# Spreads of four expert pairs read from SBUF rows, a thirteenth weight slot, and two edits of order in an attention and expert block on eight cores

## The chip, the cores and the metric

The kernel runs on all eight cores of one Trainium2 chip, in one launch. Each core computes 512 of the 4096 tokens, and the cores exchange nothing. The metric is the device time of the slowest core in microseconds, the median over runs; lower is better.

## The reference

All sums are in float32. `x` has 4 sequences of 1024 tokens with 128 features. Cut to what matters:

```python
Q, K, V = x @ W1 + b1, x @ W2 + b2, x @ W3 + b3
attn = softmax(Q @ K.T / sqrt(128))                 # over the 1024 tokens of a sequence
x = layernorm(x + (attn @ V) @ W4 + b4)             # "x1" below

scores = sigmoid(x @ gate_w.T)                      # 64 experts in 8 groups
sc = scores + gate_bias                             # the 4 groups with the best two-sums stay,
tidx = top_k(masked(sc), 8)                         # and of these the 8 best experts
tw = 2.5 * scores[tidx] / sum(scores[tidx])         # w_dense: zero for all other experts

for e in range(64):                                 # expert e, hidden size 64
    y += w_dense[:, e] * ((silu(x @ We_gate[e]) * (x @ We_up[e])) @ We_down[e])
shared = (silu(x @ Ws_gate) * (x @ Ws_up)) @ Ws_down
x = layernorm(x + y + shared)
```

## The kernel before

A core first does attention for its own 512 tokens against the 1024 of its sequence, then the first layernorm, whose result `x1` is kept turned (features on the partitions). Every expert is computed for every token and scaled by its weight, which is zero for most. The 64 experts are taken as 32 pairs, q = 1 to 32: two experts of 64 hidden units fill the 128 partitions. For each pair TensorE makes a gate product, an up product and a down product, each as three matmuls (lines 232 to 234), since a float32 operand is split into a high and a low part: ScalarE copies the high part (line 697 is the copy helper), VectorE or POOL subtracts to get the low part. The engines run programs written out by hand; semaphores join them, and each engine keeps its written order.

Weights. SP loads the raw weights of two pairs at once ("group", 384 KB) into one of RAW = 12 slots (`load_group`, line 377). ScalarE copies the high part out (`split_group`) and POOL writes the low part over the raw weights (`rest_of_group`, line 865). A later group takes the slot of group g - 12, once TensorE has finished that group's down products (semaphore `dn_ps`). There are 16 groups; the last four are loaded between the spreads, behind pairs 8, 12, 16 and 18 (`LOADS_BEHIND`).

Routing. VectorE computes the weights of the 64 experts for its tokens, TensorE turns them, and VectorE copies them into `w_rows` (line 1196): 64 partitions, one for each expert, with 512 tokens (2 KB) in each. A pair's weights have to stand in all 64 partitions of each expert's hidden units ("spread"). For pairs 1 to 4 (`KEPT`) TensorE spreads them with a matmul. For pairs 5 to 32 DMAs do it: SP stores `w_rows` to `w_scratch` in DRAM (line 390), waits for it, and then issues two DMAs for each pair (`load_spread`, line 383), each of which reads one row of `w_scratch` 64 times and writes it to 64 partitions of `w_spread`. There are eight slots for pairs in `w_spread`; from pair 13 on a spread waits until the pair eight before it has been used.

A pair in the long last part goes like this. TensorE makes the gate product eight pairs ahead; ScalarE applies silu (`silu(q)`, line 789). For most pairs (`weighted_on_pool`) POOL multiplies that by the spread (`weigh`, line 912), and VectorE multiplies the up product by the result (line 1173). For pairs 5, 8, 11 and so on VectorE multiplies by silu (line 1163) and then by the spread (line 1177). The product stays in PSUM; ScalarE copies its high part (`split_hidden`), VectorE makes the low part (`rest_of_hidden`, line 1182), and TensorE adds the down product into one PSUM bank. The bank of a pair's up product is free for the pair four later when its low part is made, so a late spread stops TensorE about four pairs on. VectorE makes the product of pair q ahead of the low part of pair q - 1.

The first layernorm works in halves of two token tiles. VectorE takes the mean and variance, POOL raises the variance to the power -1/2 (`root`, line 869), VectorE makes both tiles of `x1` (`normalise`, line 1020), TensorE turns them (`turn_x1`, line 516), ScalarE copies the high part and VectorE subtracts (`turned_x1_lo`, line 1024). The routing starts from there.

Of the kernel before, what the change touches and what calls it, by code (L numbers as in the profile page):

```python
# [16 lines left out]
ALU = mybir.AluOpType  # L17
ACT = mybir.ActivationFunctionType
# [4 lines left out]
HALF = 512  # L23
# [5 lines left out]
GONE = -3e38  # L29

OWN_HI = 4
RAW = 12
KEPT = 4
SILUS = 12
HID = 5
# [3 lines left out]

LEAD = 8  # L40
LAG = 4
LOADS_BEHIND = (8, 12, 16, 18)
REST_BEHIND = (7, 10, 12, 13, 16, 19, 22)


# [25 lines left out]
def block_kernel(nc, x, first_in, then_in, w_pairs, w_scratch, out):  # L71
    S, D = x.shape
    E = 2 * w_pairs.shape[1]
    F = P // 2
# [14 lines left out]
    with ctx:  # L89
# [106 lines left out]
        sem = {}  # L196
        for name in (
            "first_in", "then_in", "x_own_in", "x_other_in", "out_done",
            "idle_dve", "const_dve", "spreads", "exp_loaded", "xT_ps", "xT_hi_sb", "xT_lo_sb", "qk_ps", "shift_ps", "vo_ps", "qk_hi_sb", "qk_lo_sb",
            "a_bias_sb", "shift_sum_sb", "shift_sb", "wvo_sb", "brow_sb", "xb_sb", "xv_hi_sb", "xv_lo_sb",  # L200
            "a_ps", "a_hi_sb", "a_lo_sb", "score_ps", "max_sb", "probs_sb", "pT_ps", "pT_hi_sb", "pT_lo_sb",
            "pv_ps", "oT_sb", "proj_ps", "inv_sb", "res_sb", "bn_sb", "mv_sb", "ve_sb", "rstd_sb", "x1_sb", "x1T_ps", "x1T_hi_sb", "x1T_lo_sb",
            "gw_hi_sb", "gw_lo_sb", "logit_ps", "exp_sb", "routing", "w_ready", "wT_ps", "wT_hi_sb", "wT_lo_sb", "rows_sb", "rows_out", "ident_two_sb", "chooser_sb", "spread_ps",
            "shared_hi_sb", "shared_lo_sb", "w_hi_sb", "w_lo_sb", "shared_down_sb", "shared_ps", "gate_ps", "up_ps", "shared_silu_sb", "silu_sb", "up_sb", "gated_pool", "weighted_sb", "late_gated_sb", "hid_sb", "hid_hi_sb",
            "hid_lo_sb", "x1T_sum_sb", "dn_ps", "yT_sb", "yt_ps", "bn2_sb", "mv2_sb", "eps_sb", "sqrt_loaded", "std2_sb", "rstd2_sb", "shift2_sb", "y_act", "y_dve", "held",
        ):
            sem[name] = ctx.enter_context(nc.semaphore(name))
# [5 lines left out]
        def cols(bank, t):  # L213
            return ps[:, bank, t * P:(t + 1) * P]
# [4 lines left out]
        def x_res(j):  # L219

            return cols(PV[min(j, 2)], max(j, 2))
# [50 lines left out]
        def spread_slot(q):  # L272

            return (q - KEPT - 1) % SPREADS

        def spread_landed(q):

            return sem[f"spread_in{spread_slot(q)}"], 32 * ((q - KEPT - 1) // SPREADS + 1)
# [85 lines left out]
        @block.sync  # L364
        def _(sp):
            def load_x(h, name):
                sp.dma_start(x_tok[:, NT * h:NT * (h + 1), :], x[h * HALF:(h + 1) * HALF, :].rearrange("(p t) d -> p t d", t=NT)).then_inc(sem[name], 16)

            sp.dma_start(first[:, :], first_in).then_inc(sem["first_in"], 16)
            load_x(0, "x_own_in")  # L370
            load_x(1, "x_other_in")
            sp.dma_start(then[:, :], then_in).then_inc(sem["then_in"], 16)

            def load_group(g):
                if g >= RAW:
                    sp.wait_ge(sem["dn_ps"], 2 * (g - RAW) + 2 + 1)
                sp.dma_start(w_raw[:, g % RAW, :, :], w_pairs[:, 2 * g:2 * g + 2, :]).then_inc(sem[f"w_in{g}"], 16)

            def load_spread(q):
                if q > KEPT + SPREADS:  # L380
                    sp.wait_ge(*spread_free(q - SPREADS))
                for k in range(2):
                    sp.dma_start(w_spread[k * F:(k + 1) * F, spread_slot(q), :],
                                 w_scratch[2 * (q - 1) + k:2 * (q - 1) + k + 1, :].to_broadcast([F, HALF])).then_inc(spread_landed(q)[0], 16)

            for g in range(RAW):
                load_group(g)

            sp.wait_ge(sem["rows_sb"], 1)
            sp.dma_start(w_scratch, w_rows[:, :]).then_inc(sem["rows_out"], 16)  # L390
            sp.wait_ge(sem["rows_out"], 16)
            for q in range(KEPT + 1, PAIRS + 1):
                load_spread(q)
                if q in LOADS_BEHIND:
                    load_group(RAW + LOADS_BEHIND.index(q))

            for h in range(2):
                sp.wait_ge(sem["y_act"], count(2 * (h + 1), norm_on_scalar))
                sp.wait_ge(sem["y_dve"], count(2 * (h + 1), lambda j: not norm_on_scalar(j)))
                sp.dma_start(out.rearrange("(p t) d -> p t d", t=NT)[:, 2 * h:2 * h + 2, :], y_out[:, 2 * h:2 * h + 2, :]).then_inc(sem["out_done"], 16)  # L400
            sp.wait_ge(sem["out_done"], 32)
# [3 lines left out]
        def _(pe):  # L405
# [103 lines left out]
                    mm.then_inc(sem["proj_ps"], 1)  # L509

            def turn_x1(h):
                pe.wait_ge(sem["x1_sb"], 2 * (h + 1))
                if h:
                    pe.wait_ge(sem["x1T_lo_sb"], 1)
                for t in range(2 * h, 2 * h + 2):
                    mm = nc.tensor.transpose(cols(X1_TURN, t), x1[:, t, :], ident)
                mm.then_inc(sem["x1T_ps"], 1)

# [176 lines left out]
        def _(act):  # L695
            def copy(to, of, **more):
                return nc.scalar.activation(to, of, ACT.Copy, **more)  # L697
# [15 lines left out]
            def split_group(g):  # L713
                act.wait_ge(sem[f"w_in{g}"], 16)
                copy(split_slot(g)[0], w_raw[:, g % RAW, :, :]).then_inc(sem["w_hi_sb"], 1)
# [26 lines left out]
            def out_turned(n):  # L742
                act.wait_ge(sem["pv_ps"], n + 1)
                copy(oT[:, n, :], ps[:, PV[n], 0:2 * P]).then_inc(sem["oT_sb"], 1)

            def turned_x1(h):
                act.wait_ge(sem["x1T_ps"], h + 1)
                copy(part(x1T_hi, h), part(ps[:, X1_TURN, :], h)).then_inc(sem["x1T_hi_sb"], 1)
# [21 lines left out]
            copy(shared_hi[:, :], shared_raw).then_inc(sem["shared_hi_sb"], 1)  # L770
            for g in range(3, SPLIT + 1):
                split_group(g)
            out_turned(2)
            turned_x1(0)
            exp_logits(0)
            act.wait_ge(sem["shared_lo_sb"], 1)
            copy(shared_hi[0:F, P:2 * P], shared_raw[F:P, P:2 * P]).then_inc(sem["shared_down_sb"], 1)
            turned_x1(1)
            exp_logits(1)

# [4 lines left out]
            def silu(q):  # L785
                act.wait_ge(sem["gate_ps"], q)
                if q - SILUS > KEPT:
                    act.wait_ge(*silu_free(q - SILUS))
                nc.scalar.activation(silu_of(q), ps[:, gate_bank(q), :], ACT.Silu).then_inc(sem["silu_sb"], 1)  # L789
# [5 lines left out]
            def split_hidden(q):  # L795
                act.wait_ge(*hidden_done(q))
                if q >= HID:
                    act.wait_ge(sem["dn_ps"], q - HID + 1)
                copy(hid_hi[units(q), hid_slot(q), :], hidden_of(q)).then_inc(sem["hid_hi_sb"], 1)
# [24 lines left out]
            split_hidden(3)  # L824
            silu(14)
            split_group(9)
            silu(15)
            split_hidden(4)
            split_hidden(5)
            silu(16)  # L830
            split_hidden(6)
# [102 lines left out]
        def _(ve):  # L934
# [56 lines left out]
            def inverse(m):  # L991
                two = slice(2 * m, 2 * m + 2)
                ve.wait_ge(sem["probs_sb"], 2 * m + 2)
                v.reciprocal(inv_sum[:, two], row_sum[:, two]).then_inc(sem["inv_sb"], 1)
# [17 lines left out]
            def variances(h):  # L1012
                two = slice(2 * h, 2 * h + 2)
                ve.wait_ge(sem["mv_sb"], 2 * h + 2)
                v.tensor_scalar(var_eps[:, two], mv[:, two, 1], EPS, None, ALU.add).then_inc(sem["ve_sb"], 1)

            def normalise(h):
                ve.wait_ge(sem["rstd_sb"], h + 1)
                for j in range(2 * h, 2 * h + 2):
                    v.tensor_scalar(x1[:, j, :], x_res(j), mv[:, j, 0:1], rstd[:, j:j + 1], ALU.subtract, ALU.mult).then_inc(sem["x1_sb"], 1)  # L1020

            def turned_x1_lo(h):
                ve.wait_ge(sem["x1T_hi_sb"], h + 1)
# [17 lines left out]
            def one_more(h):  # L1041
                two = slice(2 * h, 2 * h + 2)
                ve.wait_ge(sem["exp_sb"], h + 1)
                step(v.tensor_scalar(exp_neg[:, two, :], exp_neg[:, two, :], 1.0, None, ALU.add))

            def sigmoid(tiles):
                before()
                step(v.reciprocal(sig[:, tiles, :], exp_neg[:, tiles, :]))
# [82 lines left out]
            stats(1)  # L1131
            moments(1)
            variances(0)
            inverse(1)
            normalise(0)
            turned_x1_lo(0)
# [4 lines left out]
            moments(2)  # L1141
            moments(3)
            variances(1)
            one_more(0)
            sigmoid(slice(0, 1))
            normalise(1)
            sigmoid(slice(1, 2))
            turned_x1_lo(1)
            add_bias(0)
# [170 lines left out]
```

## Time and profile before

| | us |
|---|---|
| median of 3 runs | 111.75 (111.0 to 112.71) |
| the profiled execution, its own time | 112.68 |
| its span, first to last instruction, slowest core (core 4) | 110.9 |
| spans of the eight cores | 108.9 to 110.9 |

The span lies 1.8 us below the time of its own execution: what comes before the first and after the last instruction isn't in it. All times of rows are from the start of the span of core 4. The busy time of an engine is the time in which it worked; "SPq" is the time in which SP issued DMAs, whose transfers then run by themselves on 16 DMA engines, in the order of issue.

### The profile page before, as it was taken

The page shows a single profiled execution, that of the slowest core. Times are in us where ns is not written, and L with a number is a line of the kernel's source. Part 1 is how long each engine was busy: PE and PEld are TensorE (multiplying, and loading weights), DVE is VectorE, ACT ScalarE, POOL GpSimd, SP SyncE. Part 2 cuts the span into 40 slices and gives each one's busy share as a digit, 9 for nine tenths or more (in the row PEclk, how much of TensorE's full clock was granted, in tenths as well). Part 3 has the DMA queues.
Part 4 walks back from the last instruction along what each step waited for, and adds up shares of the span by engine and source line. Part 5 has one row for each costly group of instructions (what it writes and reads, how often), then busy time and mean ns, then how long its engine had stood idle before and what let it go on. Part 6 is the DMA issues. An engine that isn't in the chain of part 4 may idle for free.

```text
span 110.9 us, 1723 instructions; the slowest of 8 cores (108.9 to 110.9 us)
## 1 busy us (share of the span) xinstructions
PE 100.2 (90%) x516; PEld 80.6 (73%) x516; DVE 83.8 (76%) x228; ACT 72.2 (65%) x132; POOL 67.3 (61%) x53
## 2 busy tenths in 40 slices
PE   5878997999989989999899599999999999999940
PEld 2666877997769848877577388888888888888840
DVE  1377949775779889989775495899676687999681
ACT  5181899997317998988576389388755462445631
POOL 0044693079970033999790999997899999900000
PEclk9999999999999999999999999999999999999997
DMA  3999999800000000018999999999994414000002
GB/s 83 188 249 270 327 315 330 313 35 3 3 0 6 0 0 0 6 41 170 157 236 257 209 242 241 231 229 236 269 245 148 168 58 140 0 0 0 0 0 95
DMA packets 7737, 15.25 MB, mean 138 GB/s; under 512 B 1264, under 2 KB 1648, under 8 KB 7728
## 3 DMA queue, kind: packets, MB, share of 16 engines
q1 hardware_dynamic: 7728, 15.15, 53.6%
q8 instruction: 4, 0.07, 0.2%
q14 instruction: 5, 0.04, 0.1%
HBM read 14.75 MB, written 0.39 MB: 137 GB/s over the span
## 4 chain that ended last, share of the span: by engine, by line
PE 56%; DMA 14%; ACT 9%; DVE 7%; POOL 6%; SPq 3%; issue 2%; DVEq 0%; POOLq 0%
PE ps L232 17%; PE ps L234 16%; PE ps L233 16%; DMA w_raw<-w_pairs 8%; DMA w_spread<-w_scratch 6%; POOL w_lo L865 3%; PE ps L487 2%; ACT gated L735 2%; ACT gated L789 2%; PE ps L477 2%; ACT gated L697 1%; POOL rstd L869 1%; POOL act_g L912 1%; ACT L789 1%; DVE gated L981 1%
## 5 line engine op out<-in xcount | busy, mean ns | idle before, releaser
L697 ACT ACTIVATE hid_hi<-ps 128x512 fp32r<-128x512 f32 (+2 forms) x36 | 20.8, 585 | 13.0 <-DVE ps L1173 7.3
L912 POOL TENSOR_TENSOR act_g<-act_g,w_spread 128x512 f32<-128x512 f32 x20 | 25.5, 1304 | 4.6 <-DMA w_spread<-w_scratch 4.6
L865 POOL TENSOR_TENSOR w_lo<-w_raw,shared_room 128x768 fp32r<-128x768 f32 x12 | 22.1, 1850 | 8.0 <-DVE masked L1089 8.0
L234 PE MATMUL ps<-x1T_hi,w_lo 128*128 128x512 f32 (+1 forms) x70 | 26.2, 375 | 0.0
L789 ACT ACTIVATE act_g<-ps 128x512 f32<-128x512 f32 x28 | 16.5, 600 | 8.4 <-PE ps L234 7.8
L1182 DVE TENSOR_TENSOR hid_lo<-ps,hid_hi 128x512 fp32r<-128x512 f32 x31 | 21.1, 683 | 0.5 <-ACT hid_hi L697 0.5
L232 PE MATMUL ps<-x1T_hi,shared_room 128*128 128x512 f32 (+1 forms) x49 | 19.4, 396 | 1.3 <-DVE hid_lo L1182 1.3
L233 PE MATMUL ps<-x1T_lo,shared_room 128*128 128x512 f32 (+1 forms) x49 | 19.1, 390 | 0.0
L1173 DVE TENSOR_TENSOR ps<-act_g,ps 128x512 f32<-128x512 f32 x19 | 13.2, 692 | 7.7 <-POOL act_g L912 5.9
L234 PEld LDWEIGHTS ps<-x1T_hi,w_lo 128*128 128x128 f32 x70 | 13.1, 188 | 2.6
L232 PEld LDWEIGHTS ps<-x1T_hi,shared_room 128*128 128x128 f32 x49 | 9.2, 188 | 4.1 <-DVE hid_lo L1182 2.2
L234 PE MATMUL ps<-hid_hi,w_lo 128*128 128x512 f32 x31 | 12.2, 393 | 0.0
L865 POOL TENSOR_TENSOR w_lo<-w_raw,w_hi 128x768 fp32r<-128x768 f32 x4 | 7.3, 1836 | 7.4 <-ACT w_hi L697 7.4
L233 PEld LDWEIGHTS ps<-x1T_lo,shared_room 128*128 128x128 f32 x49 | 9.2, 189 | 2.0
L697 ACT ACTIVATE shared_room<-w_raw 128x768 fp32r<-128x768 f32 x12 | 9.9, 844 | 0.0
L232 PE MATMUL ps<-hid_hi,shared_room 128*128 128x512 f32 x23 | 9.1, 394 | 0.0
L233 PE MATMUL ps<-hid_lo,shared_room 128*128 128x512 f32 x23 | 9.0, 392 | 0.0
L232 PE MATMUL ps<-x1T_hi,w_hi 128*128 128x512 f32 (+1 forms) x21 | 7.7, 365 | 0.4 <-ACT gated L789 0.4
L233 PE MATMUL ps<-x1T_lo,w_hi 128*128 128x512 f32 (+1 forms) x21 | 7.2, 341 | 0.0
L865 POOL TENSOR_TENSOR shared_room<-x_tok,shared_room 128x512 fp32r<-128x512 f32 x2 | 2.6, 1278 | 7.1 <-ACT shared_room L697 7.1
L234 PEld LDWEIGHTS ps<-hid_hi,w_lo 128*128 128x128 f32 x31 | 5.8, 188 | 1.3
L1163 DVE TENSOR_TENSOR ps<-act_g,ps 128x512 f32<-128x512 f32 x8 | 5.5, 689 | 1.6 <-PE ps L234 1.5
(185 smaller groups left out, 209.6 us busy)
## 6 DMA issues: line engine op xcount, KB each, us to landing
w_spread<-w_scratch SPq DMA_DIRECT2D x56, 128.0 KB, 5.6
w_raw<-w_pairs SPq DMA_DIRECT2D x16, 384.0 KB, 10.6
x_tok<-x SPq DMA_DIRECT2D x2, 256.0 KB, 4.0
then<-then_in SPq DMA_DIRECT2D x1, 384.0 KB, 6.0
out<-x_tok SPq DMA_DIRECT2D x2, 128.0 KB, 1.7
first<-first_in SPq DMA_DIRECT2D x1, 194.0 KB, 2.5
w_scratch<-w_rows SPq DMA_DIRECT2D x1, 128.0 KB, 2.3
```

Of the source, the lines that this page charges most:

```text
L232: nc.tensor.matmul(to, lhs[0], rhs[0], start=start, stop=False)
L233: nc.tensor.matmul(to, lhs[0], rhs[1], start=False, stop=False)
L234: return nc.tensor.matmul(to, lhs[1], rhs[0], start=False, stop=stop)
L477: mm = nc.tensor.transpose(cols(TURN[j] + h, t), probs[:, j, k * P:(k + 1) * P], ident)
L487: nc.tensor.matmul(ps[:, PV[j], 0:2 * P], xv_hi[:, k, :], pT[j][:, k, :, :].rearrange("p s d -> p (s d)"), start=(k == 0), stop=False)
L697: return nc.scalar.activation(to, of, ACT.Copy, **more)
L789: nc.scalar.activation(silu_of(q), ps[:, gate_bank(q), :], ACT.Silu).then_inc(sem["silu_sb"], 1)
L865: return nc.gpsimd.tensor_tensor(to, a, hi.bitcast(F32), ALU.subtract)
L912: nc.gpsimd.tensor_tensor(silu_of(q), silu_of(q), w_spread[:, spread_slot(q), :], ALU.mult).then_inc(sem["weighted_sb"], 1)
L1163: v.tensor_tensor(hidden_of(q), silu_of(q), hidden_of(q), ALU.mult).then_inc(sem["late_gated_sb"], 1)
L1173: v.tensor_tensor(hidden_of(q), silu_of(q), hidden_of(q), ALU.mult).then_inc(sem["hid_sb"], 1)
L1182: v.tensor_tensor(to, hidden_of(q), hid_hi[units(q), hid_slot(q), :].bitcast(F32), ALU.subtract).then_inc(sem["hid_lo_sb"], 1)
```

## The change

There are four edits. The number of raw weight slots goes from 12 to 13, so the load of group 12 stands with the first twelve and no longer behind pair 8. The spreads of pairs 5 to 8 read their rows from `w_rows` in SBUF, each row lying in one partition, and no longer from `w_scratch`; the wait for the store to DRAM moves from before pair 5 to before pair 9. On ScalarE the copy of pair 4's product stands before silu of pair 15. And of each half of `x1` VectorE makes only the even tile; for the odd one it subtracts the mean as soon as the variances are out, and ScalarE multiplies by the scale. In the second half the even tile also moves ahead of the first reciprocal of the routing.

```diff
-RAW = 12
+RAW = 13
...
-LOADS_BEHIND = (8, 12, 16, 18)
+FROM_ROWS = 8
+LOADS_BEHIND = (12, 16, 18)
...
                 for k in range(2):
-                    sp.dma_start(w_spread[k * F:(k + 1) * F, spread_slot(q), :],
-                                 w_scratch[2 * (q - 1) + k:2 * (q - 1) + k + 1, :].to_broadcast([F, HALF])).then_inc(spread_landed(q)[0], 16)
+                    row = 2 * (q - 1) + k
+                    if q <= FROM_ROWS:
+                        weights_of = w_rows[row:row + 1, :].unsqueeze(1).to_broadcast([1, F, HALF])
+                    else:
+                        weights_of = w_scratch[row:row + 1, :].to_broadcast([F, HALF])
+                    sp.dma_start(w_spread[k * F:(k + 1) * F, spread_slot(q), :], weights_of).then_inc(spread_landed(q)[0], 16)
...
             sp.dma_start(w_scratch, w_rows[:, :]).then_inc(sem["rows_out"], 16)
-            sp.wait_ge(sem["rows_out"], 16)
             for q in range(KEPT + 1, PAIRS + 1):
+                if q == FROM_ROWS + 1:
+                    sp.wait_ge(sem["rows_out"], 16)
                 load_spread(q)
...
             def turn_x1(h):
-                pe.wait_ge(sem["x1_sb"], 2 * (h + 1))
+                pe.wait_ge(sem["x1_sb"], h + 1)
...
+                    if t % 2:
+                        pe.wait_ge(sem["x1_act_sb"], h + 1)
...
+            def scaled_x1(h):
+                act.wait_ge(sem["centred_sb"], h + 1)
+                act.wait_ge(sem["rstd_sb"], h + 1)
+                j = 2 * h + 1
+                nc.scalar.activation(x1[:, j, :], x1[:, j, :], ACT.Identity, scale=rstd[:, j:j + 1]).then_inc(sem["x1_act_sb"], 1)
...
+            split_hidden(4)
             silu(15)
-            split_hidden(4)
...
+            def centre(h):
+                j = 2 * h + 1
+                v.tensor_scalar(x1[:, j, :], x_res(j), mv[:, j, 0:1], None, ALU.subtract).then_inc(sem["centred_sb"], 1)
...
             variances(1)
+            centre(1)
             one_more(0)
+            normalise(1)
             sigmoid(slice(0, 1))
-            normalise(1)
             sigmoid(slice(1, 2))
```

Line numbers of the changed kernel are higher, by up to 22. In the rows below "x12" is a count of like instructions in a row.

On SP, from the loads of the raw weights to the loads behind pair 12, before:

```order
L377 DMA w_raw<-w_pairs 128x768 x12
L390 DMA w_scratch<-w_rows 64x512
L383 DMA w_spread<-w_scratch 64x512 x8
L377 DMA w_raw<-w_pairs 128x768
L383 DMA w_spread<-w_scratch 64x512 x8
L377 DMA w_raw<-w_pairs 128x768
```

and now:

```order
L378 DMA w_raw<-w_pairs 128x768 x13
L395 DMA w_scratch<-w_rows 64x512
L389 DMA w_spread<-w_rows 64x1x512 x8
L389 DMA w_spread<-w_scratch 64x512 x8
L378 DMA w_raw<-w_pairs 128x768
```

The first eight spread DMAs have `w_rows` as their source, and the load that stood behind them is the thirteenth at the start.

On ScalarE, around the copies of the products of pairs 3 to 5 (`hid_hi`) and silu of pairs 14 and 15 (`act_g`), before:

```order
L697 ACTIVATE hid_hi<-ps 128x512
L789 ACTIVATE act_g<-ps 128x512
L697 ACTIVATE shared_room<-w_raw 128x768
L789 ACTIVATE act_g<-ps 128x512
L697 ACTIVATE hid_hi<-ps 128x512 x2
```

and now:

```order
L705 ACTIVATE hid_hi<-ps 128x512
L805 ACTIVATE act_g<-ps 128x512
L705 ACTIVATE shared_room<-w_raw 128x768
L705 ACTIVATE hid_hi<-ps 128x512
L805 ACTIVATE act_g<-ps 128x512
L705 ACTIVATE hid_hi<-ps 128x512
```

Of the two copies behind silu of pair 15 the first, that of pair 4, now stands ahead of it.

On VectorE, from the variances of the second half of `x1` to the low part of the turned half, before (`sig` is the reciprocal of the sigmoid, one tile of tokens in each):

```order
L1015 TENSOR_SCALAR var_eps<-mv 128x2
L1044 TENSOR_SCALAR exp_neg<-exp_neg 128x128
L1048 RECIPROCAL sig<-exp_neg 128x64
L1020 TENSOR_SCALAR x<-ps,mv,rstd 128x128 x2
L1048 RECIPROCAL sig<-exp_neg 128x64
L1024 TENSOR_TENSOR x1T_lo<-ps,x1T_hi 128x256
```

and now:

```order
L1031 TENSOR_SCALAR var_eps<-mv 128x2
L1040 TENSOR_SCALAR x<-ps,mv 128x128
L1064 TENSOR_SCALAR exp_neg<-exp_neg 128x128
L1036 TENSOR_SCALAR x<-ps,mv,rstd 128x128
L1068 RECIPROCAL sig<-exp_neg 128x64 x2
L1044 TENSOR_TENSOR x1T_lo<-ps,x1T_hi 128x256
```

One of the two tiles is made without the scale and ahead of the power, and both reciprocals stand behind the other.

## Rows read from the trace of the kernel before

**Rows 1.** The page's head: span, and TensorE's busy time.
```profile
span 110.9 us, 1723 instructions; the slowest of 8 cores (108.9 to 110.9 us)
...
PE 100.2 (90%) x516; PEld 80.6 (73%) x516; DVE 83.8 (76%) x228; ACT 72.2 (65%) x132; POOL 67.3 (61%) x53
```

**Rows 2.** Busy time by stage; two short stretches around the SBUF stores.
```profile
core 4: us, PE busy (x) PEld busy (x) DVE busy (x) ACT busy (x) POOL busy (x), PEclk, DMA share, GB/s
23.00:32.00 9.00, 8.33 (x64) 7.01 (x62) 6.23 (x23) 4.91 (x10) 8.79 (x8) 1.00 0.01 4
...
53.30:64.00 10.70, 8.93 (x37) 6.39 (x36) 6.83 (x11) 5.94 (x11) 7.31 (x6) 1.00 0.98 214
64.00:104.50 40.50, 40.50 (x180) 32.97 (x179) 33.34 (x55) 25.26 (x44) 31.76 (x23) 1.00 0.60 149
104.50:111.00 6.50, 2.19 (x20) 2.00 (x18) 3.39 (x16) 1.74 (x6) 0.00 (x0) 0.91 0.12 40
...
47.00:47.80 0.80, 0.80 (x6) 0.60 (x5) 0.54 (x2) 0.78 (x2) 0.80 (x2) 1.00 0.77 164
108.90:110.10 1.20, 0.00 (x0) 0.00 (x0) 0.00 (x0) 0.00 (x0) 0.00 (x0) 0.87 0.62 219
```

**Rows 3.** The chain of waits around pair 9: start, duration, what.
```profile
54.31 6.60 DMA w_spread<-w_scratch
61.03 1.30 POOL act_g L912
...
63.78 0.50 PE ps L232
```

**Rows 4.** Timeline of POOL before pair 9: start, duration, line, operation, idle before.
```profile
53.91 2.54 POOL L912 TENSOR_TENSOR act_g<-act_g,w_spread 128x512 f32<-128x512 f32 x2 [0.79 <-DMA w_spread<-w_scratch]
56.41 1.85 POOL L865 TENSOR_TENSOR w_lo<-w_raw,shared_room 128x768 fp32r<-128x768 f32 x1
61.03 2.52 POOL L912 TENSOR_TENSOR act_g<-act_g,w_spread 128x512 f32<-128x512 f32 x2 [2.77 <-DMA w_spread<-w_scratch]
```

**Rows 5.** Timeline of SP, from the store of the rows on.
```profile
45.91 0.51 SPq L390 DMA_DIRECT2D w_scratch<-w_rows  x1
...
48.21 4.93 SPq L383 DMA_DIRECT2D w_spread<-w_scratch  x8
...
53.19 0.58 SPq L377 DMA_DIRECT2D w_raw<-w_pairs  x1
```

**Rows 6.** The spreads' view by tile: issue to landing.
```profile
DMA to landing us min/median/max: 2.9/5.6/9.2
```

**Rows 7.** Timeline around the second half of x1: POOL, VectorE, ScalarE.
```profile
30.20 0.70 POOL L869 TENSOR_TENSOR rstd<-var_eps,minus_half 128x2 f32<-128x2 f32 x1
...
30.94 0.73 DVE L1020 TENSOR_SCALAR x<-ps,mv,rstd 128x128 f32<-128x128 f32 x2
31.58 0.54 DVE L1048 RECIPROCAL sig<-exp_neg 128x64 f32<-128x64 f32 x1
32.61 0.42 DVE L1024 TENSOR_TENSOR x1T_lo<-ps,x1T_hi 128x256 fp32r<-128x256 f32 x1 [0.49 <-ACT x1T_hi L697]
...
33.99 0.28 ACT L752 ACTIVATE exp_neg<-ps 128x128 f32<-128x128 f32 x1 [1.41 <-PE ps L234]
```

**Rows 8.** Timeline around part 4: ScalarE, VectorE, TensorE.
```profile
52.58 0.60 ACT L789 ACTIVATE act_g<-ps 128x512 f32<-128x512 f32 x1 [0.48 <-PE ps L234]
...
53.07 1.08 ACT L697 ACTIVATE hid_hi<-ps 128x512 fp32r<-128x512 f32 x2
...
53.70 1.29 DVE L1182 TENSOR_TENSOR hid_lo<-ps,hid_hi 128x512 fp32r<-128x512 f32 x2 [0.47 <-ACT hid_hi L697]
...
54.44 0.50 PE L232 MATMUL ps<-hid_hi,w_hi 128*128 128x512 f32 x1 [0.50 <-DVE hid_lo L1182]
```

**Rows 9.** The page's DMA issues: both stores from SBUF, count, KB, us to landing.
```profile
out<-x_tok SPq DMA_DIRECT2D x2, 128.0 KB, 1.7
...
w_scratch<-w_rows SPq DMA_DIRECT2D x1, 128.0 KB, 2.3
```

More of the change, by code:

```diff
@@ L201, in block_kernel @@
             "a_ps", "a_hi_sb", "a_lo_sb", "score_ps", "max_sb", "probs_sb", "pT_ps", "pT_hi_sb", "pT_lo_sb",
-            "pv_ps", "oT_sb", "proj_ps", "inv_sb", "res_sb", "bn_sb", "mv_sb", "ve_sb", "rstd_sb", "x1_sb", "x1T_ps", "x1T_hi_sb", "x1T_lo_sb",
+            "pv_ps", "oT_sb", "proj_ps", "inv_sb", "res_sb", "bn_sb", "mv_sb", "ve_sb", "rstd_sb", "x1_sb", "centred_sb", "x1_act_sb", "x1T_ps", "x1T_hi_sb", "x1T_lo_sb",
             "gw_hi_sb", "gw_lo_sb", "logit_ps", "exp_sb", "routing", "w_ready", "wT_ps", "wT_hi_sb", "wT_lo_sb", "rows_sb", "rows_out", "ident_two_sb", "chooser_sb", "spread_ps",
@@ L772, in _ @@
                 split_group(g)
+            scaled_x1(0)
             out_turned(2)
@@ L777, in _ @@
             copy(shared_hi[0:F, P:2 * P], shared_raw[F:P, P:2 * P]).then_inc(sem["shared_down_sb"], 1)
+            scaled_x1(1)
             turned_x1(1)
@@ L1018, in normalise @@
                 ve.wait_ge(sem["rstd_sb"], h + 1)
-                for j in range(2 * h, 2 * h + 2):
-                    v.tensor_scalar(x1[:, j, :], x_res(j), mv[:, j, 0:1], rstd[:, j:j + 1], ALU.subtract, ALU.mult).then_inc(sem["x1_sb"], 1)
+                j = 2 * h
+                v.tensor_scalar(x1[:, j, :], x_res(j), mv[:, j, 0:1], rstd[:, j:j + 1], ALU.subtract, ALU.mult).then_inc(sem["x1_sb"], 1)
+            def centre(h):
+                j = 2 * h + 1
+                v.tensor_scalar(x1[:, j, :], x_res(j), mv[:, j, 0:1], None, ALU.subtract).then_inc(sem["centred_sb"], 1)
             def turned_x1_lo(h):
@@ L1133, in _ @@
             variances(0)
+            centre(0)
             inverse(1)
```

## The prediction, made before the changed kernel was run

> **What bounds the kernel now.** I read the page's head first: TensorE is busy for 100.2 of 110.9 us [rows 1], so a gain has to come from one of its few gaps, and a loss from a new one. The table of stages says where they are: from 64.0 to 104.5 TensorE has no idle time at all (180 matmuls, 0.225 us each), while between 53.3 and 64.0 it misses 1.77 us, and there the DMA engines are 98% busy at 214 GB/s [rows 2]. The chain of waits crosses that stretch through a transfer: the spread of pair 9 takes 6.60 us, the multiply on POOL starts at 61.03 when it lands, and TensorE resumes at 63.78 [rows 3]. POOL sat 2.77 us for that same transfer [rows 4]. The DMA queue itself shows why it is late: the store of the rows to DRAM goes out at 45.91, nothing follows until its completion lets SP go on at 48.21, then eight spreads take 4.93 us of issuing (0.62 each), then a weight load of 384 KB goes ahead of pair 9 [rows 5]. From issue to landing a spread takes 2.9 us at best [rows 6].
>
> **The change, part by part.** Times are those of the profiled execution: 112.68 us, span 110.9, so 1.8 around it. The median of the runs shown is 111.75, 0.93 lower; I carry the difference over to it.
>
> *x1's odd tile on ScalarE.* Today VectorE makes both tiles of a half in 0.73 us after POOL's power operation of 0.70 [rows 7]. Now it subtracts the mean of the odd tile while POOL works, and after the power makes one tile (0.37) beside a ScalarE operation on 128x128, for which the row is 0.28. So x1 is complete 0.36 sooner. VectorE now has both reciprocals (0.54 each) behind its tile, ending near 32.2 as neighbours overlap by 0.1 (31.58 against 30.94 + 0.73); the subtraction that started at 32.61 can start at 32.3. I take 0.3 us for the second half; in the first half POOL's splits decide when the next power runs, so nothing. Bounds: a loss of 0.1 if ScalarE's operation and its semaphore follow instead of running beside, a gain of 0.36. TensorE's new wait holds back one transpose and what is behind it, in the same stretch; on ScalarE the operation stands ahead of copies that wait for TensorE in any case.
>
> *Part 4 copied sooner.* Now the copy of pair 4 waits behind silu(15), which sat 0.48 us for TensorE's gate 15; VectorE then idles 0.47, and TensorE 0.50 at 54.44 [rows 8]. With the copy first I take back 0.45. It delays silu(15) by one copy, which POOL needs only ten pairs later, so there is no price.
>
> *Thirteenth slot.* One load of 384 KB leaves the queue between pairs 8 and 9 and joins the twelve at the start, behind all of them; the DMA engines are 1% busy from 23 to 32 us [rows 2], which hides it (1.1 us at 353 GB/s if they were not). What it frees is 0.58 us of SP and about 1.8 us of transfer at 214 GB/s ahead of pair 9.
>
> *Spreads of pairs 5 to 8 from the rows.* This takes away the wait for the store: they are issued from 46.1 on, 1.8 us sooner. The wait stands before pair 9 now, at about 51, when the store has long landed; behind it queue all later spreads, and it costs nothing. But each of the eight copies reads one row of 2 KB, which lies in one partition, 64 times (131,072 bytes). No transfer of this trace reads a single partition. From below: if the source does not matter, a copy moves at the 353 GB/s of the final store, 0.37 us, less than SP's 0.62 for issuing. From above: the two stores are the only transfers that read from SBUF, 128 KB each [rows 9]. The final store reads 128 partitions and moved 219 GB/s at a share of 0.62, that is 353 while busy, 22.1 per engine. The store of the rows reads 64 partitions and moved 164 at 0.77: 213 while busy, 13.3 per engine [rows 2]. If the rate simply went with partitions, one would give 3.3 GB/s, 39 us a copy. I take a reading between, as it explains the two rows best: at half the partitions two engines share the path that one had before, and the path carries 2 x 13.3 = 26.6 GB/s. Sixteen engines that all read one partition share one such path: 131,072 / 26,600 = 4.93 us a copy, 39.4 for eight, eight times SP's pace.
>
> The Trainium skill, "SBUF — State Buffer", section "Door 1: The DMA port swizzle", has the rule behind this: a DMA's rate goes by how many of 16 ports its partitions reach, 27.6 GB/s measured for partitions 0..3. The two stores agree in direction (213 against 353 GB/s). By its figure a copy is 4.75 us by estimate and the sum comes out 1.4 us lower.
>
> *The sum.* Rows ready 0.3 sooner. The store's data moved from 47.0 to 47.8 and SP went on at 48.21, so 0.4 from last byte to semaphore. The first copy then moves from 47.45, the eighth is through at 47.45 + 39.4 = 86.85. Engines take their work in order, so pair 9's two spreads from DRAM come behind it: 2 x 0.37, landed at 88.0. POOL's multiply of pair 9 starts then instead of at 61.03: +27.0. All behind it keeps its order and its durations, and TensorE already runs without a gap there, so nothing is caught up. The gain on part 4 and the shorter queue vanish in this wait. One thing is late besides: TensorE waits some 8 us between pairs (2 x 4.93 less its nine matmuls, 2.0) where it hardly waits now. Its granted clock is 1.00 until 104.5 and 0.91 in the last stage, where it is mostly idle [rows 2]; if it drops from 2.4 to 1.2 GHz in those waits, the first matmuls after pair 9 cost 0.225 more each, 4 us if seventeen do. I take 1, between 0 and 4. Together +28.0: 138.9 of span, 140.7 for the profiled execution, **139.8 us** on the median.
>
> **The rivals.** *First, the source does not matter* (not slower). Copies go at SP's pace, pair 9 is issued at about 51.1 and lands before POOL has finished the split ahead of it, at 57.5 (56.41 + 1.85 less the 0.79 that POOL waited for pair 6 [rows 4]). The 2.77 us of POOL and the gap at TensorE, 1.26 of 1.77, go; with 0.45 and 0.3 that is 2.0 us, 109.8. For it: a DRAM row read 64 times over moves at 214 GB/s [rows 2], so the repeating alone does no great harm. Against it: the two stores' rates. It decides while a copy takes less than about 1.5 us: pair 9 then lands at 47.45 + 8 x 1.5 + 0.74 + 0.4 = 60.6, as late as today. The Trainium skill, "DMA: Bandwidth & Descriptors", section "Where 436 GB/s comes from", speaks for it: SBUF to SBUF is bound by the fabric at 435 GB/s, HBM traffic by about 358. No run here shows an SBUF to SBUF copy yet; by that rule the time is this rival's.
>
> *Second, the path is wider or two are used at once* (pairs 5 and 6 lie in other partitions than 7 and 8): 53 GB/s, 2.46 us a copy, 19.7 in all. Pair 9 lands at 68.3, +7.3: 119.0. Against it: engines take copies in the order of issue.
>
> *Third, the rate goes with partitions*: 39 us a copy, 315 in all, over 400 us. Against it: this would put one partition at a seventh of what a single engine moves.
>
> **How the numbers follow.** A difference of 2%, 2.2 us, is about what a measurement of this kernel can tell from no change. Forecast 0.71; first rival 0.21 (its 2.0 us lie just inside the bound: 0.12 the same, 0.09 faster); second 0.06; third 0.02. Slower: 0.71 + 0.06 + 0.02 = 0.79. The forecast's own range is 132 to 150: 22.1 GB/s, what one engine moves, gives 5.93 us a copy and 147.8; a path an eighth wider and no loss of clock gives 134; the clock adds up to 3. To leave out no more than 2 in 10 the range must also take in the second rival and most of the first: 110 to 150.
>
> **What would show it.** Right: copies from the rows land at steps of about 5 us, the eighth near 87; DMA engines busy at some 27 GB/s from 47.5 to 87; TensorE waiting for some 4 us for pair 5 and for about 8 us for each of pairs 6, 7 and 8; pair 9's multiply near 88; the stretch behind it as long as now. The x1 step: reciprocals behind one tile of 0.37 and w_rows ready near 45.6. Wrong: landings at 2 to 4 us from issue and TensorE without a gap at 62. If the steps are near 2.5 us the path was mis-sized; if TensorE idles at copies that have landed, the cause is another.

## The result, and the profile after

The changed kernel takes 139.08 us (median of 4 runs, 138.36 to 139.32); the kernel before took 111.87 beside it (4 runs, 111.0 to 112.71). The ratio is 1.245, with a 95% interval from 1.236 to 1.255: slower by a quarter. The profiled execution took 139.32 us, with a span of 137.5 on core 0, 26.6 longer than the span of before [rows 1].

On the chips of the experiments below, most runs of every kernel had some cores at a granted clock near 0.83, so these experiments are compared by runs without such cores ("undisturbed"), and by the spans of single cores at a clock above 0.95 where there are few such runs (for far_rows and the two-pair kernels, whose own waits lower the clock, by the runs that are left).

The page's head, and from its slices TensorE's busy tenths, its granted clock and what the DMA engines moved (40 slices of 3.4 us):

```profile
span 137.5 us, 1727 instructions; the slowest of 8 cores (133.8 to 137.5 us)
...
PE 109.2 (79%) x516; PEld 87.9 (64%) x516; DVE 84.5 (61%) x228; ACT 74.0 (54%) x134; POOL 67.6 (49%) x53
...
PE   6999999998989995079000084999999999999980
...
PEclk9999999999999999856855555569999999999997
...
GB/s 92 240 281 305 332 302 264 2 0 7 0 0 0 51 27 25 26 27 28 46 27 27 27 38 183 204 257 185 258 216 233 222 173 92 152 8 0 0 0 76
```

One hole is new. From slice 14 on, at 48 us, the DMA engines move some 27 GB/s for ten slices (46 and 38 in two of them); in that time TensorE falls idle twice, and its clock falls to half. In front of the hole and behind it the digits are 9 as before. SP's timeline shows what fills it:

```profile
45.31 0.52 SPq L395 DMA_DIRECT2D w_scratch<-w_rows  x1
45.87 26.95 SPq L389 DMA_DIRECT2D w_spread<-w_rows  x8
72.86 13.41 SPq L389 DMA_DIRECT2D w_spread<-w_scratch  x8
```

In before eight spreads took SP 4.93 us [rows 5]; the eight that read `w_rows` take 26.95, and the eight behind them, which read DRAM, 13.41. The busy times by stage (core 0, columns as in [rows 2]):

```profile
47.80:50.00 2.20, 2.20 (x11) 1.46 (x9) 2.13 (x4) 2.18 (x4) 2.20 (x2) 1.00 0.91 27
73.00:78.00 5.00, 0.00 (x0) 0.00 (x0) 0.00 (x0) 0.00 (x0) 1.03 (x1) 0.50 0.90 27
75.00:88.00 13.00, 6.57 (x15) 4.71 (x16) 4.59 (x8) 3.84 (x7) 5.82 (x5) 0.50 0.74 94
88.00:92.00 4.00, 4.00 (x11) 3.15 (x10) 3.88 (x7) 2.69 (x5) 3.93 (x3) 0.53 0.94 260
92.00:131.00 39.00, 39.00 (x172) 31.76 (x171) 30.14 (x49) 22.69 (x39) 28.25 (x21) 1.00 0.51 141
```

From 47.8 on and still at 78 the DMA engines are nine tenths busy and move 27 GB/s in all. "Busy" says nothing of the rate here: before's DMA engines, 98% busy, moved 214 [rows 2]. From 92 to 131 TensorE has no idle time, as from 64.0 to 104.5 in before [rows 2].

Where the spreads land is read from the engines that wait for them. VectorE weights pairs 5 and 8, POOL pairs 6, 7 and 9. VectorE:

```profile
57.97 0.70 DVE L1199 TENSOR_TENSOR ps<-w_spread,ps 128x512 f32<-128x512 f32 x1 [5.95 <-DMA w_spread<-w_rows]
58.58 1.45 DVE L1204 TENSOR_TENSOR hid_lo<-ps,hid_hi 128x512 fp32r<-128x512 f32 x2
68.54 0.70 DVE L1195 TENSOR_TENSOR ps<-act_g,ps 128x512 f32<-128x512 f32 x1 [8.51 <-POOL act_g L928]
78.34 0.70 DVE L1195 TENSOR_TENSOR ps<-act_g,ps 128x512 f32<-128x512 f32 x1 [9.11 <-POOL act_g L928]
78.94 0.68 DVE L1204 TENSOR_TENSOR hid_lo<-ps,hid_hi 128x512 fp32r<-128x512 f32 x1
...
84.30 0.70 DVE L1199 TENSOR_TENSOR ps<-w_spread,ps 128x512 f32<-128x512 f32 x1 [4.07 <-DMA w_spread<-w_rows]
84.90 0.68 DVE L1204 TENSOR_TENSOR hid_lo<-ps,hid_hi 128x512 fp32r<-128x512 f32 x1
```

POOL (these rows answer to [rows 4]):

```profile
67.17 1.26 POOL L928 TENSOR_TENSOR act_g<-act_g,w_spread 128x512 f32<-128x512 f32 x1 [14.65 <-DMA w_spread<-w_rows]
76.97 1.26 POOL L928 TENSOR_TENSOR act_g<-act_g,w_spread 128x512 f32<-128x512 f32 x1 [8.54 <-DMA w_spread<-w_rows]
...
85.19 2.58 POOL L928 TENSOR_TENSOR act_g<-act_g,w_spread 128x512 f32<-128x512 f32 x2 [5.19 <-DMA w_spread<-w_scratch]
```

Pairs 5, 6, 7, 8 and 9 are weighted at 57.97, 67.17, 76.97, 84.30 and 85.19. TensorE pays for it in three waits:

```profile
59.32 0.80 PE L233 MATMUL ps<-hid_hi,w_hi 128*128 128x512 f32 x1 [5.98 <-DVE hid_lo L1204]
...
79.68 0.79 PE L233 MATMUL ps<-x1T_hi,shared_room 128*128 128x512 f32 x1 [14.26 <-DVE hid_lo L1204]
...
85.64 0.80 PE L233 MATMUL ps<-x1T_hi,shared_room 128*128 128x512 f32 x1 [1.76 <-DVE hid_lo L1204]
```

That is 22.0 us. All three are ended by a low part from VectorE. Read with VectorE's rows: the products of pairs 5, 6, 7 and 8 start at 57.97, 68.54, 78.34 and 84.30, but the low part of pair 6 stands behind the product of pair 7 (78.94), and that of pair 7 behind the product of pair 8 (84.90). So one late spread holds two pairs. The chain of waits follows it back to SP (this answers to [rows 3]):

```profile
49.03 4.85 SPq L389
...
53.92 4.85 SPq L389
...
58.81 4.85 SPq L389
...
67.84 16.36 DMA w_spread<-w_rows
...
84.30 0.70 DVE ps L1199
85.00 0.60 DVE hid_lo L1204
...
85.64 0.80 PE ps L233
86.44 0.43 PE ps L234
...
91.56 0.39 PE ps L234
91.95 0.23 PE ps L235
```

It runs through pair 8 on VectorE, not through pair 9 on POOL as in before. And it shows the price of the clock: from 85.64 to 91.95 fourteen matmuls take 6.31 us, 0.43 each but the first, where 0.23 is the rate behind them. In before the first took 0.50 [rows 3], and with thirteen of 0.23 that is 3.5 us: the clock costs 2.8. It happens at a granted clock of 0.50 to 0.53, which is 1.2 of 2.4 GHz, after TensorE had been idle in most of the time from 53 on.

One part of the change is seen apart from all this, the step in `x1` on VectorE (it answers to [rows 7]):

```profile
30.65 0.41 DVE L1036 TENSOR_SCALAR x<-ps,mv,rstd 128x128 f32<-128x128 f32 x1 [0.43 <-POOL rstd L885]
30.98 1.13 DVE L1068 RECIPROCAL sig<-exp_neg 128x64 f32<-128x64 f32 x2
32.02 0.41 DVE L1044 TENSOR_TENSOR x1T_lo<-ps,x1T_hi 128x256 fp32r<-128x256 f32 x1
```

One tile of 0.41 us, both reciprocals behind it, and the subtraction 1.37 us behind the start of the tile (core 4 has the same 1.37). In before it came 1.67 behind (30.94 to 32.61 [rows 7]; 1.68 on core 0).

### The profile page after: what moved, and what is told of

It is laid out like the page before. It is cut to its first block, busy times and chain, and to the rows that moved or that the text cites. A ratio compares the mean times of both kernels' runs of the same rounds, so it can differ in the third digit from the quotient of the medians.

```text
span 137.5 us, 1727 instructions; the slowest of 8 cores (133.8 to 137.5 us)
## 1 busy us (share of the span) xinstructions
PE 109.2 (79%) x516; PEld 87.9 (64%) x516; DVE 84.5 (61%) x228; ACT 74.0 (54%) x134; POOL 67.6 (49%) x53
## 4 chain that ended last, share of the span: by engine, by line
PE 51%; SPq 16%; DMA 15%; DVE 6%; ACT 5%; POOL 4%; issue 2%; DVEq 0%; POOLq 0%
SPq L389 16%; PE ps L233 15%; PE ps L234 14%; PE ps L235 14%; DMA w_spread<-w_rows 12%; DMA x_tok<-x 3%; POOL w_lo L881 3%; PE ps L483 3%; PE ps L493 2%; ACT gated L805 2%; PE ps L414 1%; ACT gated L705 1%; POOL rstd L885 1%; ACT L805 1%; DVE sig L1068 1%
## 5 line engine op out<-in xcount | busy, mean ns | idle before, releaser
L233 PE MATMUL ps<-x1T_hi,shared_room 128*128 128x512 f32 (+1 forms) x49 | 21.6, 441 | 16.0 <-DVE hid_lo L1204 16.0
L235 PE MATMUL ps<-x1T_hi,w_lo 128*128 128x512 f32 (+1 forms) x70 | 28.1, 401 | 0.0
L233 PEld LDWEIGHTS ps<-x1T_hi,shared_room 128*128 128x128 f32 x49 | 10.4, 212 | 19.5 <-DVE hid_lo L1204 17.2
L234 PE MATMUL ps<-x1T_lo,shared_room 128*128 128x512 f32 (+1 forms) x49 | 21.2, 432 | 0.0
L235 PEld LDWEIGHTS ps<-x1T_hi,w_lo 128*128 128x128 f32 x70 | 14.4, 206 | 3.1
L235 PE MATMUL ps<-hid_hi,w_lo 128*128 128x512 f32 x31 | 12.9, 416 | 0.0
L234 PEld LDWEIGHTS ps<-x1T_lo,shared_room 128*128 128x128 f32 x49 | 10.6, 215 | 2.4
L1199 DVE TENSOR_TENSOR ps<-w_spread,ps 128x512 f32<-128x512 f32 x8 | 5.6, 696 | 10.2 <-DMA w_spread<-w_rows 10.0
L233 PE MATMUL ps<-hid_hi,w_hi 128*128 128x512 f32 x8 | 4.2, 531 | 6.0 <-DVE hid_lo L1204 6.0
L235 PEld LDWEIGHTS ps<-hid_hi,w_lo 128*128 128x128 f32 x31 | 6.3, 202 | 1.5
## 6 DMA issues: line engine op xcount, KB each, us to landing
w_spread<-w_rows SPq DMA_DIRECT2D x8, 128.0 KB, 16.9
```

The source lines that it names most:

```text
L233: nc.tensor.matmul(to, lhs[0], rhs[0], start=start, stop=False)
L234: nc.tensor.matmul(to, lhs[0], rhs[1], start=False, stop=False)
L235: return nc.tensor.matmul(to, lhs[1], rhs[0], start=False, stop=stop)
L1199: v.tensor_tensor(hidden_of(q), w_spread[:, spread_slot(q), :], hidden_of(q), ALU.mult).then_inc(sem["hid_sb"], 1)
```

## The experiments

The theory: all the loss is that a copy from one row of `w_rows` draws on one path of SBUF, which carries 27 GB/s whatever the number of DMA engines. Its rivals: a copy from SBUF to SBUF is slow as such; the repeated reading of one source is slow; one of the other three edits has a part in it.

**The rows from DRAM again, all else as changed.**

```diff
-FROM_ROWS = 8
+FROM_ROWS = 4
```

> The changed kernel with all spreads from DRAM again (the wait for the store stands before pair 5), the three other edits kept. Theory A (the copies that read one partition take about 4.9 us each and bring the whole loss) and theory B (any copy from SBUF to SBUF is that slow) both expect the loss gone: about 109.8 us, 1.8% under the kernel before. Theory C (another of the edits brings the loss, such as the odd tile on ScalarE or the order of the copies) expects more than 130 us.

Measured: 110.42 and 110.48 us in its two undisturbed runs, spans of undisturbed cores 108.2 (median of 34) against 109.1 for before (44). The loss is gone, so the source of those eight copies makes all of it, and what is left of the change beats both kernels by a little. On POOL of this kernel, around pair 9:

```profile
53.41 2.55 POOL L928 TENSOR_TENSOR act_g<-act_g,w_spread 128x512 f32<-128x512 f32 x2 [0.86 <-DMA w_spread<-w_scratch]
55.92 1.85 POOL L881 TENSOR_TENSOR w_lo<-w_raw,shared_room 128x768 fp32r<-128x768 f32 x1
57.71 2.56 POOL L928 TENSOR_TENSOR act_g<-act_g,w_spread 128x512 f32<-128x512 f32 x2
```

Pair 9 has no wait at all now, where it waited 2.77 us [rows 4].

> The kernel of from_dram once more, since there its fast runs (110.42 and 110.48 us) had none of the kernel before beside them. Theory A: the loss is gone, and the three other edits give 1 to 2% against the kernel before: ratio 0.98 to 0.99. If the other edits give nothing, the ratio is 1.00.

> The kernel of from_dram a third time, for an interval: the spans of its undisturbed cores had a median of 108.2 us in both earlier jobs, those of the kernel before 109.1. Theory A: a ratio near 0.99, with the loss gone; the kernel that beats both.

The repeats gave 111.14, and 111.36 and 110.57; spans 108.3 (40 cores) and 108.3 (42), against 109.15 (60 cores) and 109.15 (54). The five undisturbed runs have a median of 110.57, the six of before seen in all (111.0, 111.62, 111.75, 111.99, 112.71, 113.49) of 111.87, or of 111.75 without the last, which lies apart. So this version is faster by about 1%, 0.85 us by the spans. These runs are too few for an interval on the times; the sign rests on the spans, which gave it on two chips and in all three comparisons.

**A source of 64 partitions.** The copy keeps its size and both its ends in SBUF, but it reads all 64 rows of `w_rows`, each from its own partition, in place of one row 64 times. Pairs 5 to 8 are then scaled by the weights of other experts.

```diff
-weights_of = w_rows[row:row + 1, :].unsqueeze(1).to_broadcast([1, F, HALF])
+weights_of = w_rows[:, :]
```

> The changed kernel, but each of the eight copies reads all 64 rows of w_rows, one from each partition, in place of one row 64 times; so pairs 5 to 8 are scaled by other experts' weights. Bytes, destination, number of DMAs and place in the queue stay. Theory A (what costs is that one partition is read) expects the pace of the rows' store, 213 GB/s or 0.62 us a copy, which is SP's own pace: 109 to 111 us, no wait at pair 9. Theory B (SBUF to SBUF is slow as such) expects copies of about 4.9 us and 139 us as measured.

From the page's DMA issues (count, KB, us to landing):

```profile
w_spread<-w_rows SPq DMA_DIRECT2D x8, 128.0 KB, 2.4
```

2.4 us against 16.9 in the changed kernel, and spans of 108.0 (14 undisturbed cores). SBUF to SBUF is not slow as such: that rival falls. Against the rows from DRAM a source that costs nothing is worth little: 108.0 against 108.2, less than these spans can tell apart, as those of single cores scatter by 0.6 us.

**Two pairs from the rows.** Four copies, half the dose.

```diff
-FROM_ROWS = 8
+FROM_ROWS = 6
```

> The changed kernel with pairs 5 and 6 alone read from the rows in SBUF, four copies in place of eight. Theory A: four copies of 4.85 us fewer, six DRAM spreads ahead of pair 9 in their place at about 0.5 us each, POOL's multiply of pair 9 near 71 in place of 85.2: 124 us, between 121 and 127. If the loss were a fixed price of switching the source it would stay at 139 us.

The three runs have a median of 135.19 us; the two undisturbed cores of the profiled one have spans of 123.8 and 125.5. It was run again:

> The kernel of two_pairs once more, whose first runs were disturbed on all but two cores (123.8 and 125.5 us of span there). Theory A as before: four copies of 4.85 us instead of eight, 121 to 127 us.

126.66 us and 134.74; the first, undisturbed, has spans of 123.0 to 124.9. POOL of this kernel:

```profile
66.90 2.48 POOL L928 TENSOR_TENSOR act_g<-act_g,w_spread 128x512 f32<-128x512 f32 x2 [14.83 <-DMA w_spread<-w_rows]
...
71.11 2.51 POOL L928 TENSOR_TENSOR act_g<-act_g,w_spread 128x512 f32<-128x512 f32 x2
```

Pair 9 is multiplied at 71.11, as expected. The time is 2.7 us above the number expected and inside its range. From 110.57 with no copy to 126.66 with four and 139.08 with eight: 4.0 and then 3.1 us a copy. One part of the first step is paid once and not for each copy: here too fourteen matmuls behind the last wait run at half clock (70.83 to 77.17 us), which costs 2.8 as in the changed kernel. Without it the first four copies cost 3.3 each.

**The path by itself.** The kernel before, with DMAs of 128 KB from `x_tok` in SBUF to a DRAM buffer of their own, issued and awaited one after the other while SP has nothing to do. Each takes 64 rows of 2 KB from a few partitions (first partition, step, count).

```diff
+PROBES = ((8, 1, 1), (8, 1, 4), (8, 4, 4))
...
+            for n, (first_row, step, rows) in enumerate(PROBES):
+                source = x_tok[first_row:first_row + step * (rows - 1) + 1:step, 0:NT, :].rearrange("p t d -> p (t d)").unsqueeze(1).to_broadcast([rows, F // rows, HALF])
+                sp.dma_start(probe_out.rearrange("(a b) s -> a b s", a=rows), source).then_inc(sem[f"probe{n}"], 16)
+                sp.wait_ge(sem[f"probe{n}"], 16)
```

> The kernel before with three more DMAs in the idle stretch ahead of the routing, one after the other, each 64 pieces of 2 KB (128 KB) from the tokens in SBUF to DRAM: from partition 8 alone, 64 times; from partitions 8, 9, 10, 11, 16 times each; from partitions 8, 12, 16, 20, 16 times each. They add work and change no output. With about 1.7 us of issue and landing around the data: the first takes 4.9 + 1.7 = 6.6 us if reading is what limits. The second takes 6.6 again if neighbours share one path, and about 3.2 if each partition has its own (four engines at 22 GB/s). The third takes about 3.2 in both cases. If writing to SBUF were the cause in the changed kernel, the first would take about 2.3 us like the store of the rows.

Stretches within the three transfers (an undisturbed core; columns as in [rows 2], the last two are DMA share and GB/s):

```profile
25.50:27.50 2.00, 1.83 (x14) 1.29 (x13) 0.81 (x4) 1.24 (x3) 1.90 (x2) 1.00 0.88 28
31.40:36.00 4.60, 4.29 (x33) 4.05 (x34) 3.85 (x17) 2.61 (x5) 1.06 (x1) 1.00 0.25 29
38.10:39.30 1.20, 1.20 (x6) 0.76 (x4) 0.87 (x10) 1.15 (x3) 0.00 (x0) 1.00 0.26 102
```

Partition 8 alone: 28 GB/s with all 16 engines busy. Partitions 8 to 11: 29 with a quarter of them busy. Partitions 8, 12, 16 and 20: 102, with the same quarter. So neither the destination (here DRAM) nor the number of engines sets the rate, and four neighbours share one path. The repeating is in all three, and the third runs at 102: the rival of repeated reading falls too. The second run of this kind:

```diff
-PROBES = ((8, 1, 1), (8, 1, 4), (8, 4, 4))
+PROBES = ((0, 32, 4), (0, 1, 16), (0, 8, 16), (0, 1, 64))
```

> The kernel before with four more DMAs of 128 KB from the tokens in SBUF to DRAM in the idle stretch: from partitions 0, 32, 64, 96 (16 times each); from 0 to 15 (4 times each); from 0, 8, 16 and so on to 120 (4 times each); from 0 to 63 (once each). Theory A with one path of 27 GB/s for each group of four neighbours: the first has four engines at 22 to 25 GB/s, 1.3 to 1.5 us of data; the second four paths, 108 GB/s, 1.2 us; the third sixteen paths, 0.4 us; the last as the rows' store, 213 GB/s, 0.62 us. The Trainium skill, SBUF — State Buffer, section Door 1: The DMA port swizzle, joins partitions 32 apart to one port: by it the first has two ports and takes 2.4 us of data, and the third eight, 0.62 us.

```profile
24.90:27.10 2.20, 1.96 (x15) 1.43 (x15) 1.13 (x5) 1.54 (x3) 2.09 (x3) 1.00 0.24 51
29.30:30.00 0.70, 0.70 (x8) 0.70 (x7) 0.63 (x4) 0.42 (x2) 0.59 (x2) 1.00 0.94 111
32.00:32.70 0.70, 0.47 (x5) 0.27 (x3) 0.57 (x2) 0.09 (x1) 0.20 (x1) 1.00 0.56 187
34.30:34.90 0.60, 0.60 (x7) 0.60 (x6) 0.53 (x4) 0.60 (x1) 0.00 (x0) 1.00 0.82 188
```

Partitions 0 to 15 are four groups of neighbours and move 111 GB/s, 28 for each group. But 0, 32, 64 and 96, four groups as well, move only 51: two paths, where a path for each group of neighbours would give some 102 as in the first probe. That reading, one of the two in the expectation, falls. The Trainium skill, "SBUF — State Buffer", section "Door 1: The DMA port swizzle", says that a partition and the one 32 above it lie on one port, and the one 64 above on another: the trace agrees with 51. The last two transfers, over sixteen groups (0, 8 and so on to 120) and over partitions 0 to 63, move 187 and 188 GB/s, in stretches too short to read a rate to better than a fifth. At 187 for 0.70 us the third has moved its 128 KB; with a path for each of its sixteen groups it would have needed some 0.4, so it too speaks for shared paths.

**Copies whose rows lie apart.** The eight copies read rows 0, 4, 8 and so on to 28, each in another group of neighbours, so that each has a path of its own. Pairs 5 to 8 are then scaled by the weights of other experts.

```diff
+far = 4 * (2 * (q - KEPT - 1) + k)
-weights_of = w_rows[row:row + 1, :].unsqueeze(1).to_broadcast([1, F, HALF])
+weights_of = w_rows[far:far + 1, :].unsqueeze(1).to_broadcast([1, F, HALF])
```

> The changed kernel, but its eight copies read rows 0, 4, 8 and so on to 28, each in another group of four partitions, so pairs 5 to 8 are scaled by other experts' weights. Theory A says that each copy alone still has one path, 4.85 us. If the engines take the copies in step, the sum stays: 139 us and copies 4.85 us apart. If engines that are ahead move on to the next copy and its path, several paths are used at once: 40 GB/s or more in the table of stages, and pair 9 earlier than 80 us.

121.85 us, spans 118.3 to 120.0. TensorE alone by stage (busy, clock, DMA share, GB/s), then POOL's row of pair 9:

```profile
core 5: us, PE busy (x), PEclk, DMA share, GB/s
48.00:52.00 4.00, 4.00 (x17) 1.00 0.85 41
52.00:56.00 4.00, 1.54 (x7) 1.00 0.85 67
56.00:60.00 4.00, 3.40 (x11) 0.76 0.83 65
60.00:64.00 4.00, 1.90 (x5) 0.81 0.81 58
...
68.08 1.28 POOL L929 TENSOR_TENSOR act_g<-act_g,w_spread 128x512 f32<-128x512 f32 x1 [2.01 <-DMA w_spread<-w_scratch]
```

41 and then 58 to 67 GB/s against 27, and pair 9 at 68.08 against 85.19, with the same eight copies of one row each. So the DMA engines do not work through the copies in step: one that has done its part of a copy goes on to the next, and copies on different paths overlap. Why it is about two paths' worth at a time and not more was not found out.

**The three other edits, one taken out at a time** from the version with the rows from DRAM, so that no wait covers them.

```diff
 FROM_ROWS = 4
-RAW = 13
+RAW = 12
-LOADS_BEHIND = (12, 16, 18)
+LOADS_BEHIND = (8, 12, 16, 18)
```

> The kernel of from_dram with twelve slots again, so that the load of group 12 stands between the spreads of pairs 8 and 9; the odd tile on ScalarE and the sooner copy of pair 4 stay. If the slot is what removed TensorE's gap ahead of 63.78, the gap comes back: 0.6 to 1.3 us more than from_dram, and POOL waits over 2 us for pair 9 again. If the earlier start of the spreads alone would have removed it, there is no difference.

```diff
 FROM_ROWS = 4
-            scaled_x1(1)
...
-                j = 2 * h
-                v.tensor_scalar(x1[:, j, :], x_res(j), mv[:, j, 0:1], rstd[:, j:j + 1], ALU.subtract, ALU.mult)
+                for j in range(2 * h, 2 * h + 2):
+                    v.tensor_scalar(x1[:, j, :], x_res(j), mv[:, j, 0:1], rstd[:, j:j + 1], ALU.subtract, ALU.mult)
...
-            centre(1)
```

> The kernel of from_dram with both tiles of x1 made by VectorE again; thirteenth slot and sooner copy of pair 4 stay. If the odd tile on ScalarE gives what the first trace showed (w_rows ready 0.45 to 0.6 us sooner), 0.3 to 0.6 us more than from_dram; if it gives nothing, the same.

```diff
 FROM_ROWS = 4
-            split_hidden(4)
             silu(15)
+            split_hidden(4)
```

> The kernel of from_dram with silu of pair 15 ahead of the copy of pair 4 again; thirteenth slot and odd tile on ScalarE stay. If the sooner copy is what removed TensorE's gap of 0.50 us near 54, that gap is back and the time 0.3 to 0.5 us more than from_dram; if another wait is behind it, the same.

Spans of undisturbed cores, against 108.3 with all three edits: 108.95 without the slot (32 cores), 108.6 without the step in `x1` (32), 108.7 without the sooner copy (26). Undisturbed runs took 111.73 us without the slot, 111.7 and 111.18 without the `x1` step; there was none without the copy. So the medians give 0.65, 0.3 and 0.4 us. The first is clear of the scatter of single cores (0.6 us); the other two are little more than these numbers of cores can tell. The sum, 1.35, is more than the 0.85 that the three bring together, which the same scatter may explain; it was not taken apart.

The traces show two of the three at work, on the six undisturbed cores of each profile. Without the slot POOL waits 1.5 to 3.0 us for pair 9 on all six, and TensorE stands 0.54 to 1.44 us near 62 on four of them. Without the sooner copy TensorE's gap of 0.50 us [rows 8] is back on all six, near 53; with it no core of the version with all three edits has that gap.

## Why the prediction came out as it did

*The path.* The main term held, and the runs show its reason. A path of 26.6 GB/s was taken from the two stores' rates; the copies moved 27, and the probe with one partition 28. A copy was put at 4.93 us; in the chain SP's issues of them follow at 4.89 (49.03, 53.92, 58.81). The spread of pair 5 was there at 57.97 (47.45 + 2 x 4.93 + 0.4 is 57.7), pair 6 at 67.17 (67.6), pair 7 at 76.97 (77.4).

*The last pair.* Here a step failed: "engines take their work in order, so pair 9's two spreads from DRAM come behind it" was used as if all engines were in the same copy at a time. Pair 8 was put at 87 and landed by 84.3, and pair 9 was multiplied at 85.19 where 88.0 was written, 2.8 us sooner. Pairs 5 and 6 read partitions 8 to 11 and share a path; pairs 7 and 8 read 12 to 15. In far_rows such copies overlapped. The changed kernel shows the overlap itself where the copies of pair 6 end and those of pair 7 begin (core 0, columns as in [rows 2]):

```profile
63.00:68.00 5.00, 2.42 (x8) 1.60 (x6) 0.00 (x0) 0.00 (x0) 0.83 (x1) 0.84 0.92 41
```

And between 83 and 84 us, with pair 8 not yet landed, the engines already moved 176 GB/s, where the copies from the rows by themselves move 27: spreads from DRAM, pair 9's first in the queue, ran beside pair 8's last copy and not behind it. It was the same sentence that spoke against the second rival, and it does not hold; the rival fails here for another reason: pairs 5 and 6, issued one after the other, are on one path, and so are 7 and 8. The landings show the second path only at the end: the steps from pair to pair are 9.2, 9.8 and then 7.3 us.

*The clock.* The term was 1 us, between 0 and 4; it is 2.8. The half clock was foreseen as possible; fourteen matmuls ran at it where the value taken, at 0.225 each, stood for some four. The two errors are of opposite sign, −2.8 for pair 9 and +1.8 for the clock, so it is in part luck that 139.8 came within 1 us of 139.08. By the trace: pair 9's multiply +24.2 (85.19 against 61.03), +2.8 for the clock, which makes 27.0, and the span grew by 26.6. The path ran by pair 8 and not by pair 9, though, so TensorE's own rows give the better sum: it resumes for good at 85.64 where it was 63.78 [rows 3], +21.9; in before it was then released by the low part of pair 8 and now by that of pair 7, so one pair is still to do, nine matmuls of 0.225 or 2.0; and the clock is 2.8. Together 26.7, against 26.6 in the span.

*TensorE's waits.* Some 4 us for pair 5 and 8 each for pairs 6, 7 and 8 were written, 28 in all. There were three, 5.98, 14.26 and 1.76, 22.0 in all. What was left out is VectorE's order, a product ahead of the low part of the pair before: the wait for pair 6 runs on into that for pair 7. The sum did not rest on how the wait is divided, only on when the last spread lands. Matmuls within the hole ran at half clock too (twelve from 59.32 on), which costs nothing, as the wait behind them is shorter by as much.

*SP.* The text had SP's wait for the store, behind pair 8, at about 51 and at no cost. The cost was none, but not at 51: SP was held in its own issues and reached pair 9 at 72.86. The loads and spreads behind were late with it, and TensorE waited for none of them longer than for pair 8.

*x1, part 4 and the slot.* In the changed kernel part 4 and the slot vanish in the wait, as written. With the rows from DRAM part 4 gains 0.4 by the spans (0.45 was written) and `x1` 0.3 (0.3), as near as these can tell. VectorE's rows show the 0.3 of `x1` better: from its tile to the subtraction 1.37 us for 1.67. In the trace of after the copy into `w_rows` started 0.11 us sooner on core 4 (45.08 against 45.19) and 0.45 sooner on core 0 (44.59 against 45.04), where 0.3 was written.

*The first rival.* It fell by own_partitions: the one partition, not SBUF, is what matters. The Trainium skill, "DMA: Bandwidth & Descriptors", section "Where 436 GB/s comes from", was named in its favour. own_partitions does not speak against it, with 2.4 us to landing, but it moved about 200 GB/s at SP's own pace (core 0, 47 to 52 us), so no run here shows 435; the changed kernel, at 27, does not follow it, as one row reaches one path. The rival's 2.0 us of gain were too much even where its condition is met: own_partitions gained 1.1 in the spans. TensorE's gap of 1.77 us [rows 2] is core 4's, the slowest; other cores had less to give. From 48 to 64 us TensorE was busy 14.2 to 15.5 of 16.0 us over the cores of before, and 15.7 to 15.9 with the rows from DRAM.

*The third rival*, a rate that goes with partitions, falls with one partition at 28 GB/s.

## What to carry to other kernels

Before a DMA's source is moved from DRAM into SBUF, look at how many partitions it reads: one row read many times over has one path of about 27 GB/s, 4.9 us for 128 KB, however many engines take part, and DRAM gave the same row eight times faster. A high DMA share beside a low GB/s was the sign of it in this profile (0.90 at 27); with only a quarter of the engines on the path the share was 0.25 at 29, so the GB/s is what to read. And a gap read on the slowest core is an upper bound on what filling it brings, since the other cores have smaller ones.

## What the runs showed of the hardware

- A single DMA engine that has a path to itself moves about 25 GB/s by estimate (102 with a quarter of 16 engines busy, partitions 8, 12, 16, 20), and a path carries 27 to 29: one path is hardly more than one engine. The prediction had 22.1 for an engine.
- SP is held by slow copies. Its first two issues of copies from the rows took 0.59 and 0.60 us, the third 1.85, and the next three 4.85 each, the pace of the copies; from issue to landing they took 16.9 us, three to four copies. SP ran ahead by so much and no more. Whether it is a count of copies or of their parts that fills up was not tried.
- Engines go on to the next copy in the queue without waiting for the others: 41 to 67 GB/s for eight copies on eight paths, 27 for those on one.
- After a wait of 14.26 us TensorE started at a granted clock of 0.50 and kept it through nine matmuls, another wait of 1.76, and fourteen more matmuls, at 0.43 us each, up to 91.95.
